# Moving stores to ScalarE's queue and part of the normalisation to ScalarE in a Fourier layer

### What is the reference?

```python
# x: (16, 64, 256, 256) float32
x_ft = rfft2(x)
top = einsum('bixy,ioxy->boxy', x_ft[:, :, :16, :16], w1)
bot = einsum('bixy,ioxy->boxy', x_ft[:, :, -16:, :16], w2)
x_spec = irfft2(out_ft)          # out_ft: zeros, with top and bot put in
x_loc = einsum('oi,bixy->boxy', conv_w, x) + conv_b
h = gelu(x_spec + x_loc + x)
# group norm: 32 groups of 2 channels, over 2 x 256 x 256 values, then * gn_w + gn_b
```

### What was edited?

Every image is normalised by two engines: VectorE takes tiles 1, 2, 4, 5, 8, 9, 12, 13 and the first half of tile 0, ScalarE takes 3, 6, 7, 10, 11, 14, 15 and the second half of tile 0, in halves, each ahead of a GELU. ScalarE also issues the stores, tile t behind the GELU of group 2t+2 of the next image. SP issues loads alone. The places where the slice's rows are split move (`SPLIT_AT`).

```diff
+SPLIT_AT = (0, 2, 4, 5, 8, 9, 12, 13)
-LEAD = 2
+ACT_NORMS = (3, 6, 7, 10, 11, 14, 15)
+DVE_NORMS = (0, 1, 2, 4, 5, 8, 9, 12, 13)
+DVE_NORM_AT = {2: 4, 3: 5, 6: 8, 7: 9, 10: 12, 11: 13}
+STORE_AT = {3: 0, 4: 1, **{2 * t + 2: t for t in range(2, TILES - 1)}, 2 * TILES - 1: TILES - 1}
...
 # SyncE
-            def stores_and_loads(b, more):
+            def loads(b, more):
...
                 for t in range(TILES):
-                    store(b, t)
-                    if t:
-                        next_load(b, t - 1)
-                next_load(b, TILES - 1)
+                    next_load(b, t)
...
 # ScalarE
+            def store(image, t):
+                b, r, _ = at_ring(image, t)
+                if t == 0 or t in ACT_NORMS:
+                    act.wait_ge(act_normed, (len(ACT_NORMS) + 1) * b + (ACT_NORMS.index(t) + 2 if t else 1))
+                if t in DVE_NORMS:
+                    act.wait_ge(normed, len(DVE_NORMS) * b + DVE_NORMS.index(t) + 1)
+                act.sem_inc(act_turn, 1)
+                act.dma_start(out_b[:, bass.ds(b, 1), t * TILE:(t + 1) * TILE]
+                              .rearrange("p a n -> p (a n)"), ring[r]).then_inc(stored[r], 16)
+
+            def norm(image, t, half):
+                b, r, _ = at_ring(image, t)
+                if t == 0:
+                    act.wait_ge(flipped, b + 1)
+                part = ring[r][:, half * GRP:(half + 1) * GRP]
+                done = nc.scalar.activation(part, part, ACT.Identity, bias=minus_shift, scale=scale)
+                if half == 1:
+                    done.then_inc(act_normed, 1)
...
                     for g in (2 * t, 2 * t + 1):
+                        if not first and t in ACT_NORMS:
+                            norm(before(image), t, g % 2)
+                        if not first and g == 2:
+                            norm(before(image), 0, 1)
                         act.wait_ge(pre, GROUPS_B * b + g + 1)
                         o = g % 2 * GRP
                         nc.scalar.activation(ring[r][:, o:o + GRP],
                                              ps_main[:, 2 * (g % 2):2 * (g % 2) + 2, :].rearrange("p a n -> p (a n)"),
                                              ACT.Gelu, bias=params[:, 0:1]).then_inc(gelu, 1)
+                        if not first and g in STORE_AT:
+                            store(before(image), STORE_AT[g])
...
+            norm((2, PHASES), 0, 1)
+            for t in ACT_NORMS:
+                for half in range(2):
+                    norm((2, PHASES), t, half)
+            for t in range(TILES):
+                store((2, PHASES), t)
...
 # VectorE
+            def flip(b):
+                nc.vector.tensor_scalar(minus_shift, shift, -1.0, None, ALU.mult).then_inc(flipped, 1)
+
             def norm(image, t):
                 _, r, _ = at_ring(image, t)
-                nc.vector.tensor_scalar(ring[r], ring[r], scale, shift, ALU.mult, ALU.subtract).then_inc(normed, 1)
+                part = ring[r][:, 0:GRP] if t == 0 else ring[r]
+                nc.vector.tensor_scalar(part, part, scale, shift, ALU.mult, ALU.subtract).then_inc(normed, 1)
...
                 if not first:
-                    for t in range(LEAD):
-                        norm(before(image), t)
+                    flip(b - 1)
+                    norm(before(image), 0)
+                    norm(before(image), 1)
+                    low_parts(b, 1, 0)
+                    norm(before(image), 2)
+                    low_parts(b, 1, 1)
                 for t in range(TILES):
                     nxt = t // SL_TILES + 1
-                    if t % SL_TILES < JJ and not (last and nxt == SL):
-                        low_parts(b + nxt // SL, nxt % SL, t % SL_TILES)
-                    if not first and t + LEAD < TILES:
-                        norm(before(image), t + LEAD)
+                    if t in SPLIT_AT and not (last and nxt == SL) and (first or t >= SL_TILES):
+                        low_parts(b + nxt // SL, nxt % SL, SPLIT_AT.index(t) % JJ)
+                    if not first and t in DVE_NORM_AT:
+                        norm(before(image), DVE_NORM_AT[t])
```

More of the change, by code:

```diff
@@ L196, in fno_layer @@
         mean_var, dev, spread = small[:, 0:2], small[:, 2:3], small[:, 3:4]
-        var_eps, rstd, scale, shift = (small[:, i:i + 1] for i in range(4, 8))
+        var_eps, rstd, scale, shift, minus_shift = (small[:, i:i + 1] for i in range(4, 9))
         scratch = nc.dram_tensor("mixed_modes", [RI * B, SLOTS, JJ, HC * MY], F32).ap()
@@ L245, in fno_layer @@
         normed = sem("normed")
+        flipped = sem("flipped")
+        act_normed = sem("act_normed")
         sp_turn = sem("sp_turn")
+        act_turn = sem("act_turn")
         stored = [sem(f"stored{i}") for i in range(RING)]
@@ L283, in fno_layer, with before @@
         block = ctx.enter_context(nc.Block())
+        def before(b):
+            return (b[0], b[1] - 1) if isinstance(b, tuple) else b - 1
         @block.sync
@@ L363, in _ @@
             fetch_modes(0)
[L366 to L372, removed]
             for t in range(NX, TILES):
@@ L397, in stores_and_loads @@
                 for t in range(TILES):
-                    store(b, t)
-                    if t:
-                        next_load(b, t - 1)
-                next_load(b, TILES - 1)
-            stores_and_loads(0, True)
+                    next_load(b, t)
+            loads(0, True)
             with sp.Fori(0, 2) as i:
                 for j in range(1, PHASES + 1):
-                    stores_and_loads((i, j), True)
+                    loads((i, j), True)
             for j in range(1, PHASES + 1):
-                stores_and_loads((2, j), 2 * PHASES + j < B - 2)
+                loads((2, j), 2 * PHASES + j < B - 2)
             for r, done in enumerate(stored):
@@ L604, in high_parts, with image @@
                     nc.scalar.copy(dst, src).then_inc(high, 1)
-            def image(image, last):
+            def store(image, t):
[15 more added lines that the diff above has]
+                    done.then_inc(act_normed, 1)
+            def image(image, first, last):
                 b = at_ring(image, 0)[0]
@@ L610, in image @@
                     nxt = t // SL_TILES + 1
-                    if t % SL_TILES < JJ and not (last and nxt == SL):
-                        high_parts(b + nxt // SL, nxt % SL, t % SL_TILES)
+                    if t in SPLIT_AT and not (last and nxt == SL):
+                        high_parts(b + nxt // SL, nxt % SL, SPLIT_AT.index(t) % JJ)
                     for g in (2 * t, 2 * t + 1):
+                        if not first and t in ACT_NORMS:
+                            norm(before(image), t, g % 2)
+                        if not first and g == 2:
+                            norm(before(image), 0, 1)
                         act.wait_ge(pre, GROUPS_B * b + g + 1)
@@ L625, in _ @@
                 high_parts(0, 0, jj)
-            image(0, False)
+            image(0, True, False)
             with act.Fori(0, 2) as i:
                 for j in range(1, PHASES + 1):
-                    image((i, j), False)
+                    image((i, j), False, False)
             for j in range(1, PHASES + 1):
-                image((2, j), j == PHASES)
+                image((2, j), False, j == PHASES)
+            norm((2, PHASES), 0, 1)
[4 more added lines that the diff above has]
+                store((2, PHASES), t)
         @block.vector
@@ L687, in low_parts @@
                     nc.vector.tensor_tensor(part[1], src, part[0].bitcast(F32), ALU.subtract).then_inc(low, 1)
+            def flip(b):
+                nc.vector.tensor_scalar(minus_shift, shift, -1.0, None, ALU.mult).then_inc(flipped, 1)
             def norm(image, t):
                 _, r, _ = at_ring(image, t)
-                nc.vector.tensor_scalar(ring[r], ring[r], scale, shift, ALU.mult, ALU.subtract).then_inc(normed, 1)
-            def before(image):
-                return (image[0], image[1] - 1) if isinstance(image, tuple) else image - 1
+                part = ring[r][:, 0:GRP] if t == 0 else ring[r]
+                nc.vector.tensor_scalar(part, part, scale, shift, ALU.mult, ALU.subtract).then_inc(normed, 1)
             def image(image, first, last):
@@ L723, in image @@
                 nc.vector.tensor_scalar(var_eps, ps_small[:, 1:2], EPS, None, ALU.add).then_inc(chain, 1)
+                if not first:
+                    dve.wait_ge(act_normed, (len(ACT_NORMS) + 1) * b)
                 dve.wait_ge(rstd_done, b + 1)
@@ L742, in _ @@
                 image((2, j), False, j == PHASES)
-            for t in range(TILES):
+            flip(B - 1)
+            for t in DVE_NORMS:
                 norm((2, PHASES), t)
```

### Where does the old version spend its time?

The page is one execution under the profiler, slowest core; times in us unless marked ns, Lnnn a source line. Parts: engine busy times, 40 slices in busy tenths (PEclk is TensorE's granted clock), DMA queues, the critical chain, the costliest instruction groups (busy, mean ns, idle before and its releaser), DMA issues.

```text
span 2424.0 us, 30915 instructions
## 1 busy us (share of the span) xinstructions
PE 1997.5 (82%) x9796; PEld 1035.4 (43%) x9796; DVE 1712.8 (71%) x2276; ACT 1036.1 (43%) x1285; POOL 665.2 (27%) x306
## 2 busy tenths in 40 slices
PE   6877786776876559999999889898898889998991
PEld 1322232222322445555555555455555555555550
DVE  2333333333342347899999989999899898999995
ACT  0121111211121346556566555565565555665650
POOL 0000000000000024344445434345444443444440
PEclk9999998998998879999999999899999999999996
DMA  9999999999999892699999999899999999999998
GB/s 362 332 346 348 363 343 327 359 361 332 350 359 328 210 328 119 257 352 355 390 361 378 374 352 358 316 406 367 352 380 356 335 370 373 373 372 365 360 407 338
DMA packets 230854, 837.07 MB, mean 345 GB/s; under 512 B 19792, under 2 KB 28880, under 8 KB 164176
## 3 DMA queue, kind: packets, MB, share of 16 engines
q1 hardware_dynamic: 229776, 823.03, 90.9%
q10 hardware_dynamic: 960, 12.58, 2.3%
HBM read 562.91 MB, written 272.63 MB: 345 GB/s over the span
## 4 chain that ended last, share of the span: by engine, by line
DMA 38%; PE 29%; DVE 17%; issue 8%; SPq 3%; ACT 3%; POOL 2%; DVEq 0%; POOLq 0%; ACTq 0%
DMA head<-in_x 19%; DMA out<-head 13%; PE ps_main L520 10%; DVE stats L713 7%; PE ps_slice L424 6%; PE ps_main L438 5%; DVE row_modes L687 4%; DVE head L691 4%; DMA out<-tail 3%; PE ps_extra L424 3%; PE ps_main L524 3%; ACT row_modes L604 2%; DMA head<-in_L_conv_w_re 2%; PE ps_slice L491 1%; POOL row_modes L776 1%
## 5 line engine op out<-in xcount | busy, mean ns | idle before, releaser
L520 PE MATMUL ps_main<-head,mix 128*128 128x512 f32 x1664 | 899.0, 622 | 69.9 <-DMA head<-in_x 39.3
L524 PE MATMUL ps_main<-idft_w,row_modes 128*128 128x256 f32 x2048 | 845.6, 495 | 0.0
L616 ACT ACTIVATE head<-ps_main,params 128x1024 f32<-128x1024 f32 x416 | 459.9, 1115 | 418.9 <-PE ps_main L524 416.8
L524 PEld LDWEIGHTS ps_main<-idft_w,row_modes 128*128 128x128 f32 x2048 | 399.7, 195 | 518.3 <-issue 518.3
L772 POOL CAST row_modes<-row_modes 32x2048 fp32r<-32x2048 f32 x128 | 263.3, 2057 | 1132.9 <-ACT row_modes L604 1113.6
L713 DVE BATCH_NORM_STATS2 stats<-head 128x6 f32<-128x512 f32 x832 | 512.7, 680 | 32.2 <-ACT head L616 32.1
L776 POOL CAST row_modes<-row_modes 32x2048 fp32r<-32x2048 f32 x128 | 345.1, 2696 | 369.0 <-DVE row_modes L687 364.7
L644 DVE STREAM_TRANSPOSE head<-ps_slice 128x512 f32<-128x512 f32 x128 | 132.9, 1055 | 368.5 <-PE ps_slice L424 189.4
L687 DVE TENSOR_TENSOR row_modes<-ps_slice,row_modes 32x512 fp32r<-32x512 f32 x512 | 352.7, 689 | 25.6 <-ACT row_modes L604 9.4
L424 PE MATMUL ps_slice<-head,dft_h 128*64 128x512 f32 x1024 | 254.0, 623 | 132.2 <-DMA head<-in_x 131.0
L604 ACT CAST row_modes<-ps_slice 32x512 fp32r<-32x512 f32 x512 | 310.3, 606 | 102.3 <-PE ps_slice L491 92.9
(11 more groups left out here) (46 smaller groups left out, 801.1 us busy)
## 6 DMA issues: line engine op xcount, KB each, us to landing
head<-in_x SPq DMA_DIRECT2D x512, 512.0 KB, 7.3
head<-in_x SPq DMA_DIRECT2D x208, 1024.0 KB, 8.3
out<-head SPq DMA_DIRECT2D x208, 1024.0 KB, 9.5
tail<-in_x SPq DMA_DIRECT2D x48, 1024.0 KB, 8.9
out<-tail SPq DMA_DIRECT2D x48, 1024.0 KB, 9.5
head<-in_L_conv_w_im ACTq DMA_DIRECT2D x8, 1024.0 KB, 16.4
modes<-mixed_modes SPq DMA_DIRECT2D x128, 64.0 KB, 3.7
head<-in_L_conv_w_re ACTq DMA_DIRECT2D x4, 1024.0 KB, 11.3
```

The costliest lines, as they stand in the source:

```text
L520: pe.matmul(bank, mix[:], ring[r][:, o:o + BANK], start=True, stop=True, skip_group_check=True)
L524: mm = pe.matmul(bank[:, a * W:(a + 1) * W], rows[sl % 2][:, row, :], idft_w[:], start=False, stop=True, skip_group_check=True)
L616: nc.scalar.activation(ring[r][:, o:o + GRP], ps_main[:, 2 * (g % 2):2 * (g % 2) + 2, :].rearrange("p a n -> p (a n)"), ACT.Gelu, bias=par ...
```

### How fast was the old version?

| what | value |
|---|---|
| median of 3 runs | 2439.45 us |
| profiled execution, its span | 2425.77 us, 2424.0 us |
| busy share of the span: TensorE, VectorE, ScalarE, GpSimd | 82%, 71%, 43%, 27% |
| bytes moved, mean rate | 837.07 MB, 345 GB/s |
| chain that ended last: DMA, PE, DVE | 38%, 29%, 17% |
| SP's waits for stores, 1120 to 2300 us | 628.5 + 154.8 us |
| TensorE's product L520 waiting for loads, 1120 to 2300 us | 38.4 + 15.7 us |

### Did it help?

The edit cost 3.3% of the run time.

The changed kernel takes 2518.57 us (median of 4 runs, 2500.71 to 2534.06) against 2438.44 us before: a ratio of 1.0329, 95% interval 1.0277 to 1.038. It is 80 us slower. The profiled execution took 2513.26 us, its span is 2511.5 us.

A forecast was written before the change was run, and what follows sets the result against it. The prediction took DMA as the tightest limit, with VectorE at 95% right behind. It summed -45 us over some 15 images and +16 us at the end to -29 us, giving 2411 us, range 2350 to 2485.

The forecast's parts named there:

- I expect 93.5 us to fall to about 90.5 us, over some 15 images -45 us: Main stretch: DMA fed through the turn between images, bytes unchanged, cuts an image from 93.5 to about 90.5 us.
- loads that no longer stand behind stores in SP's queue: SP's queue: loads no longer queue behind stores, so DMA should be fed through the turn between images; within -45 us.
- every engine nearly full from 1040 us on: Opening premise: from 1040 us VectorE busy 75.66 of 80 us, DMA share 0.94 at 368 GB/s in 1600:1680.
- The case named against the forecast: Slot reuse: store, load, products and GELU must fit three tiles; 96 us an image, 2490 us; slower had chance 0.32.
- latencies of about 7 us: Store and load in the opposing case: at about 7 us, with products and GELU, they still take 18 us.
- 4 us for products and GELU: Slot reuse in the opposing case: a group of products and its GELU take about 4 us beside store and load.
- VectorE's relief: Normalisation: seven and a half of 1.59 us leave VectorE, 11.9 us an image, so VectorE stops being a limit.
- The halves on ScalarE: ScalarE's normalisation: fifteen halves at about 1.115 us, 16.7 us, without making ScalarE a limit.
- +16 us: Kernel's end: ScalarE does fifteen halves before issuing the first of the last sixteen stores, adding 16 us.

### Why was the prediction wrong?

**Main cause.** The stores were put too late in the life of their slots. A slot's store goes out one tile behind its place in the next image, and the load into it is needed two tiles further on, so store, load, the first group's product and its GELU must follow one another within three tiles. In the kernel before a tile was normalised two tiles ahead of its place in the next image, and its store could follow at once. From 1120 to 2300 us they took 18.6 us, so a tile took 6.21 us, against 5.87 before. From the first image's statistics to the last's an image took 98.5 us against 92.9: over fifteen images +83.6 us, where the two profiled spans differ by 87.5 us. With the stores one tile earlier the kernel took 2391.43 us in place of 2518.57; with two tiles earlier 2350.77; with one tile later, and no other change, 2971.19. ScalarE's share of the normalisation, which went down by a tile with each step to earlier stores, does not explain this: with the stores moved and no normalisation on ScalarE at all the kernel took 2519.64 us.

**The step that failed: "I expect 93.5 us to fall to about 90.5 us, over some 15 images -45 us".** It treated DMA as a limit that only had to be kept fed, because its share read 0.94 to 1.00, and took for granted that loads that no longer stand behind stores in SP's queue would feed it better. In place of 3.0 us less an image took 5.6 us more. A load is released by its slot's store, not by the queue. In the stretch from 1120 to 2300 us the kernel before had store + load of 9.6 + 8.3 = 17.9 us for a tile of 5.87 us, three transfers in flight at 364 GB/s; the new place of the stores lets 14.3 us stand over 6.21 us, 2.3 in flight, at 345 GB/s. So the bytes, unchanged, took longer. (Nor was every engine nearly full from 1040 us on, as the forecast began: ScalarE was busy some 46 of 80 us.) With the stores one tile earlier an image did take 90.5 us. That the figures meet is in part chance, as the 3 us were not worked out from a row.

**The case named against the forecast is the one that came.** It said that a store, a load, a group's products and its GELU would have to fit in three tiles, and priced this round at 18 us, 96 us an image and 2490 us; measured were 18.6 us, 98.5 us and 2518.57 us. Its latencies of about 7 us came (7.2 and 7.1). Its 4 us for products and GELU agree with the 4.3 us that 18.6 leaves beside store and load, but partly by chance: where the chain was followed, the store was issued 0.29 us after the GELU began and not after its end, and from a load's landing to the next store it took 5.1 us with TensorE's clock at its lower level and 2.9 us at its upper one. The case was left out of the sum and had less than a third of the chances, although both latencies and the place of the stores could be read before. A shorter round is paid back only in part by quicker transfers: from three tiles to two, store + load fell only from 14.3 to 12.2 us, and the time of a tile rose from 6.21 to 8.14 us.

**VectorE's relief was right in kind but lay off the path.** VectorE's busy time from 1120 to 2300 us fell from 1103.60 to 919.73 us of 1180, by the tile stored from 5.49 to 4.84 us, and ScalarE did not become the limit. It bought nothing there: with VectorE keeping all sixteen tiles and only the stores moved, the kernel took 2519.64 us, the same. The halves on ScalarE cost 1.232 us each, where 1.115 us was taken. How much of the 2350.77 us with stores two tiles earlier is owed to ScalarE's share, and how much to SP's loads no longer standing behind stores, wasn't tried.

**The end was over-priced: "+16 us".** It was thought that ScalarE would finish its fifteen halves before the first of the last sixteen stores. The timeline of ScalarE at the end of the changed kernel (ACTq is its issuing of transfers, L622 the halves that it normalises):

```profile
2465.69 4.64 ACT L622 ACTIVATE head<-head,small 128x1024 f32<-128x1024 f32 x4 [6.65 <-DVE small L723]
2469.34 0.82 ACTq L613 DMA_DIRECT2D out<-head  x2
2470.23 1.23 ACT L622 ACTIVATE head<-head,small 128x1024 f32<-128x1024 f32 x1
2470.28 2.19 ACTq L613 DMA_DIRECT2D out<-head  x2
```

The first store was issued 3.65 us after the first half began, with eleven halves not yet begun. From the end of the last statistics to the end of the span the change took 51.1 us (2460.4 to 2511.5) and the kernel before 48.7 us (2375.3 to 2424.0): +2.4 us.

**The two queues did not matter by themselves.** With the stores one tile earlier DMA moved 376 GB/s on the same two queues. The Trainium skill, page "DMA: Bandwidth & Descriptors", section "Issuing engines are not separate DMA queues", says that transfers issued by different engines run on the same 16 DMA engines and interleave, and that issuing from several saves only the time of the sequencer that starts them. The runs here agree: from 1120 to 2300 us one queue gave 364 GB/s and two queues gave 261 to 386, and the place of the stores decided which.

### What carries over to other kernels?

When a buffer's slot goes round through store, load and use, count the tiles between the instruction that lets the store go and the one that needs the load, and set store + load + use over that number against the time of a tile; here too few transfers in flight held the rate down although DMA's share read 0.93. An even pace is worth having only as early as the data allow: one tile of lead was worth 127 us here and a second one another 41. In this kernel the first product behind a load waited more while each transfer landed sooner than before: the transfers had become too few, not too slow.

### What did the runs show that was not expected?

- DMA's busy share hardly tells its rate: 0.93 at 345 GB/s in the changed kernel and 0.95 at 386 GB/s with the stores two tiles earlier, both from 1120 to 2300 us. The forecast had read a share of 0.94 as a limit nearly reached.
- ScalarE issued stores while activations that precede them in its program were still running, between GELUs and at the end. In the burst at the end an issue took about 1.2 us, where between GELUs it took 0.34 us.
- TensorE's clock was lower after the longer waits. In the chain of the changed kernel the product waited 3.3 us for the load before 1628.80 and 3.6 us before 1649.03, and the first pair of products then took 2.07 us; behind a wait of 1.6 us, at 1668.89, it took 1.12 us. The granted clock (the column behind GpSimd's) just after the three waits:

```profile
1630.00:1635.00 5.00, 5.00 (x13) 2.69 (x12) 0.38 (x1) 1.11 (x1) 4.07 (x4) 0.57 0.49 128
...
1650.00:1655.00 5.00, 5.00 (x11) 2.56 (x10) 0.15 (x1) 1.30 (x2) 0.00 (x0) 0.52 0.81 274
...
1670.00:1675.00 5.00, 3.76 (x16) 2.12 (x15) 2.40 (x5) 3.62 (x4) 0.60 (x1) 1.00 1.02 401
```

The first two ran for the most part at the lower of the two levels, 1.2 GHz, the third at 2.4 GHz. In these rounds the slower products lie on the way from load to store and lengthen it by 2.2 us (5.1 against 2.9). Over the whole stretch from 1120 to 2300 us the clock hardly differs between the kernel before and the changed one, 0.95 and 0.94; it was 0.85 with the stores one tile later and 0.98 with them two tiles earlier. How much of the loss the clock carries was not tried.
